# GRU sweeps in 16 bits: the negated update gate summed on TensorE, one sigmoid for gate and complement, and an eighth 16-bit sweep

**Trace summary.** How to read it: one execution, slowest core, us unless ns; L and a number is a source line. 1 busy time by engine, 2 the same in 40 slices (tenths; PEclk the granted TensorE clock), 3 DMA queues, 4 the chain that set the end, 5 groups by cost and what they waited for, 6 DMA issues and landing times.

```text
span 138.4 us, 3657 instructions; the slowest of 8 cores (137.3 to 138.4 us)
## 1 busy us (share of the span) xinstructions
PE 117.1 (85%) x1128; PEld 88.0 (64%) x1128; DVE 123.6 (89%) x509; ACT 109.0 (79%) x449; POOL 10.3 (7%) x37
## 2 busy tenths in 40 slices
PE   5568999897787879999959888988888888999990
PEld 2257999696343446896926444866766766767980
DVE  1989899999999999994699999999999999998761
ACT  4366899988889887754799999989999998785640
POOL 7600000000000000002580000000000000000000
PEclk9996899999999999999995999999999999999998
DMA  4463960000000000000000000000000000000001
GB/s 115 135 217 91 346 189 2 5 0 5 2 0 0 0 5 2 0 5 0 2 0 0 0 7 0 0 2 5 2 0 0 0 5 2 0 2 0 5 2 31
DMA packets 2472, 4.10 MB, mean 30 GB/s; under 512 B 136, under 2 KB 1552, under 8 KB 2448
## 3 DMA queue, kind: packets, MB, share of 16 engines
q1 hardware_dynamic: 2304, 3.74, 8.9%
q10 hardware_dynamic: 144, 0.08, 0.2%
HBM read 3.76 MB, written 0.07 MB: 28 GB/s over the span
## 4 chain that ended last, share of the span: by engine, by line
PE 41%; DVE 32%; issue 12%; ACT 11%; POOL 2%; DVEq 1%; POOLq 0%
PE ps L959 40%; DVE g_new L788 8%; DVE l_d L603 4%; DVE g_d L808 3%; DVE l_ig L596 3%; DVE g_rough L798 3%; DVE g_rh L779 2%; ACT g_rz L508 2%; ACT g_rz L506 2%; DVE l_h L591 2%; ACT g_cand L498 2%; ACT g_keep L509 2%; DVE l_c L616 1%; ACT l_ifo L461 1%; DVE pick_gate L566 1%
## 5 line engine op out<-in xcount | busy, mean ns | idle before, releaser
L461 ACT ACTIVATE l_ifo<-ps 128x384 f32<-128x384 f32 (+1 forms) x52 | 25.0, 482 | 0.0
L454 ACT ACTIVATE l_g<-ps 128x128 f32<-128x128 f32 (+1 forms) x52 | 14.4, 278 | 9.3 <-PE ps L959 6.6
L506 ACT ACTIVATE g_rz<-ps 128x128 f32<-128x128 f32 (+1 forms) x64 | 18.0, 282 | 4.0 <-PE ps L959 1.7
L616 DVE TENSOR_TENSOR_SCAN l_c<-l_ifo,l_c,l_ig 128x128 f32<-128x128 f32 (+1 forms) x39 | 18.6, 476 | 0.7
L498 ACT ACTIVATE g_cand<-ps 128x128 f32<-128x128 f32 (+1 forms) x64 | 18.5, 289 | 0.4 <-PE ps L959 0.2
L959 PE MATMUL ps<-warm_rhs 128*128 128x384 bf16 (+1 forms) x67 | 17.5, 365 | 1.5 <-POOL warm_rhs L378 1.5
L509 ACT ACTIVATE g_keep<-ps 128x128 f32<-128x128 f32 (+1 forms) x64 | 18.3, 286 | 0.0
L508 ACT ACTIVATE g_rz<-ps 128x128 f32<-128x128 f32 (+1 forms) x64 | 17.8, 278 | 0.2 <-PE ps L959 0.2
L459 ACT ACTIVATE l_tc<-l_c 128x128 f32<-128x128 f32 (+1 forms) x52 | 15.8, 304 | 0.6 <-DVE l_c L616 0.6
L788 DVE TENSOR_TENSOR g_new<-g_rz,g_cand 128x128 f32<-128x128 f32 (+1 forms) x64 | 15.9, 248 | 0.4 <-ACT g_cand L498 0.4
L959 PE MATMUL ps<-g_d,gu_parts 128*128 128x128 bf16 x64 | 11.4, 224 | 3.8 <-DVE g_d L808 0.6
(11 more groups left out here) (182 smaller groups left out, 289.8 us busy)
## 6 DMA issues: line engine op xcount, KB each, us to landing
w<-in_W SPq DMA_DIRECT2D x1, 1024.0 KB
rest<-in_rest SPq DMA_DIRECT2D x1, 768.0 KB, 4.6
wx_x<-in_wx_x SPq DMA_DIRECT2D x1, 320.0 KB, 3.3
wh<-in_Wh SPq DMA_DIRECT2D x1, 256.0 KB, 2.7
wx_x<-in_wx_x SPq DMA_DIRECT2D x1, 192.0 KB, 3.4
small<-in_small ACTq DMA_DIRECT2D x1, 79.5 KB, 3.5
out<-sums SPq DMA_DIRECT2D x1, 64.0 KB, 2.6
w<-in_W SPq DMA_DIRECT2D x1, 0.5 KB
```

The lines of the kernel that those rows point to most:

```text
L454: act.activation(cell[:, j, :], l_pre(j, 3), ACT.Tanh).then_inc(l_g_ready, 1)
L461: act.activation(ifo[:, j, :, :].rearrange("p g t -> p (g t)"), l_pre(j, 0, 3), ACT.Sigmoid).then_inc(l_ifo_ready, 1)
L506: act.activation(rz[:, j, 0, :], g_pre(j, 0), ACT.Sigmoid).then_inc(g_r_ready, 1)
L616: dve.tensor_tensor_scan(l_c[:, j * CH:(j + 1) * CH], ifo[:, j, 1, :], ig[:, j, :], l_c[:, j * CH - 1:j * CH] if j else 0.0, ALU.mult, ALU ...
```

**Timings so far.**

| | before |
|---|---|
| median time of 3 runs | 140.13 us (139.99 to 140.18) |
| the profiled execution's time | 140.2 us |
| its span, slowest core | 138.4 us |
| TensorE matmuls busy | 117.1 us, 85% |
| VectorE busy | 123.6 us, 89% |
| ScalarE busy | 109.0 us, 79% |
| GRU sigmoid of r (L506), each of 64 | 282 ns |
| GRU sigmoid of z (L508), each of 64 | 278 ns |
| GRU sigmoid of minus z (L509), each of 64 | 286 ns |
| scan, f32 with f32 state (L798), each of 27 | 478 ns |
| scan, 16 bits (L798), each of 21 | 499 ns |

**Computes.**

```python
# x (2, 512, 128): LSTM over 512 steps -> banded attention, layer norm -> x2
# then, with x2 as the input sequence, a GRU over 512 steps:
z = sigmoid(x_t @ W_z + h @ U_z + vz)
r = sigmoid(x_t @ W_r + h @ U_r + vr)
hh = tanh(x_t @ W + r * h @ U + vh)
h = (1.0 - z) * h + z * hh
# then a mixture of 8 experts, top 2, and the residual
```

**Change tried.**

`GRU_ROUGH` goes from 7 to 8 with 16 sweeps in all, so sweep 7 is held in 16 bits and eight f32 sweeps are left. In sweeps 2 to 7 TensorE also keeps the sum of minus z in the columns beside the sum of z, and ScalarE takes one sigmoid of 256 columns that gives z and its complement, in place of two of 128. The sum of minus z is begun in sweep 1, for each chunk, with the negated bias and the negated input weights (f32), behind a wait on the candidate of the chunk. The two negated operands are made by ScalarE during the LSTM's sweeps 8 and 9.

```diff
-GRU_ROUGH, GRU_SWEEPS = 7, 16
+GRU_ROUGH, GRU_SWEEPS = 8, 16
+TWO_GATES_FROM = 2
...
-        g_rz16 = sb("g_rz16", [128, NCH, 2, CH], F16)
-        g_keep16 = sb("g_keep16", [128, NCH, CH], F16)
+        g_rz16 = sb("g_rz16", [128, NCH, 3, CH], F16)
+        g_keep16 = g_rz16[:, :, 2, :]
...
+        def g_neg_update(j):
+            return ps[:, G_BANK + j, CH:2 * CH]
+
+        def g_both_updates(j):
+            return ps[:, G_BANK + j, 0:2 * CH]
...
+        def both_at_once(k, rough):
+
+            return TWO_GATES_FROM <= k < rough
+
+        def kept(eng, s, k0, rough):
+
+            k = k0 + s // NCH
+            if both_at_once(k, rough):
+                eng.wait_ge(g_z_ready, s + 1)
+            else:
+                eng.wait_ge(g_keep_ready, s + 1 - ((rough - TWO_GATES_FROM) * NCH if rough and k >= rough else 0))
...
                         act.wait_ge(g_z_pre, s + 1)
-                        act.activation(rz[:, j, 1, :], g_pre(j, 1), ACT.Sigmoid).then_inc(g_z_ready, 1)
-                        act.activation(keep[:, j, :], g_pre(j, 1), ACT.Sigmoid, scale=-1.0).then_inc(g_keep_ready, 1)
+                        if both_at_once(k, rough):
+                            act.activation(g_rz16[:, j, 1:3, :].rearrange("p g t -> p (g t)"), g_both_updates(j),
+                                           ACT.Sigmoid).then_inc(g_z_ready, 1)
+                        else:
+                            act.activation(rz[:, j, 1, :], g_pre(j, 1), ACT.Sigmoid).then_inc(g_z_ready, 1)
+                            act.activation(keep[:, j, :], g_pre(j, 1), ACT.Sigmoid, scale=-1.0).then_inc(g_keep_ready, 1)
...
+            def input_negative():
+                act.wait_ge(rest_in, 16)
+                act.activation(gx_neg[:, :], gx[:, D:2 * D], ACT.Copy, scale=-1.0).then_inc(neg_ready, 1)
+
+            def pick_negative():
+                act.wait_ge(gates_picked, 1)
+                act.activation(pick_neg[:, :], pick_gate[:, GRU_BIAS + 1, :], ACT.Copy, scale=-1.0).then_inc(neg_ready, 1)
...
-                            rough_change(k, rough, g_pre(j, g), gu_parts, gu_neg, g, new[:, lo:lo + CH],
-                                         old[:, lo:lo + CH] if k > 1 else None).then_inc(gate_pre, 1)
+                            ins = rough_change(k, rough, g_pre(j, g), gu_parts, gu_neg, g, new[:, lo:lo + CH],
+                                               old[:, lo:lo + CH] if k > 1 else None)
+                            if g == 1 and both_at_once(k, rough):
+                                ins = mm(g_neg_update(j), gu_neg[:, D:2 * D], new[:, lo:lo + CH])
+                                if k > TWO_GATES_FROM:
+                                    ins = mm(g_neg_update(j), gu_parts[:, 0, D:2 * D], old[:, lo:lo + CH])
+                            ins.then_inc(gate_pre, 1)
...
+                    if rough and NCH <= s < 2 * NCH:
+
+                        i = (s + 1) % NCH
+                        pe.wait_ge(neg_ready, 2)
+                        pe.wait_ge(g_cand_ready, s - 2)
+                        mm(g_neg_update(i), bias_parts[:, :], pick_neg[:, :])
+                        mm(g_neg_update(i), gx_neg[:, :], x2T[:, i * CH:(i + 1) * CH])
```

More of the change, by code:

```diff
@@ L72, in recurrent_kernel @@
         FIRST_COLS = 4 * D + CH
+        BROWS = 96
         wx_x = sb("wx_x", [128, 4 * D + T])
@@ L90, in recurrent_kernel @@
         u_neg = sb("u_neg", [128, D])
+        gx_neg = sb("gx_neg", [128, D])
+        pick_neg = sb("pick_neg", [BROWS, CH], BF16)
         gu_rest = sb("gu_rest", [128, 2 * D])
         gu_parts = sb("gu_parts", [128, PARTS, 3 * D], BF16)
-        BROWS = 96
         bias = small[0:BROWS, BIAS:BIAS + D]
@@ L189, in g_pre @@
         def g_pre(j, g):
-            return ps[:, j, 0:CH] if g == 0 else ps[:, G_BANK + j, (g - 1) * CH:g * CH]
+            return ps[:, j, 0:CH] if g == 0 else ps[:, G_BANK + j, 2 * (g - 1) * CH:(2 * g - 1) * CH]
+        def g_neg_update(j):
+            return ps[:, G_BANK + j, CH:2 * CH]
+        def g_both_updates(j):
+            return ps[:, G_BANK + j, 0:2 * CH]
         def g_guess(j):
@@ L224, in recurrent_kernel @@
         cond_rows_ready, cond_rows_sum = sem("cond_rows_ready"), sem("cond_rows_sum")
-        prep_step = sem("prep_step")
+        prep_step, neg_ready = sem("prep_step"), sem("neg_ready")
         warm_ready, warm_set = sem("warm_ready"), sem("warm_set")
         pool_step, consts_ready = sem("pool_step"), sem("consts_ready")
-        setup_step = sem("setup_step")
+        setup_step, gates_picked = sem("setup_step"), sem("gates_picked")
         lstm_bias_ready = sem("lstm_bias_ready")
@@ L444, in _, with lstm @@
             act.dma_start(small[:, :], t_in["small"]).then_inc(small_in, 16)
-            def lstm(k0, n, rough=0, beside=None):
+            def lstm(k0, n, rough=0, beside={}):
                 for s in range(n + LAG):
                     k, j = k0 + s // NCH, s % NCH
-                    if beside and s == n + LAG - 1:
-                        beside()
+                    if s in beside:
+                        beside[s]()
                     ifo, cell = (l_ifo16, l_g16) if k < rough else (l_ifo, l_g)
@@ L531, in _ @@
             act.activation(wx16[:, 0:2 * D], wx[:, 0:2 * D], ACT.Copy).then_inc(wx16_ready, 1)
-            lstm(0, LSTM_SWEEPS * NCH, LSTM_ROUGH, lambda: take_qkv(0))
+            def input_negative():
[4 more added lines that the diff above has]
+                act.activation(pick_neg[:, :], pick_gate[:, GRU_BIAS + 1, :], ACT.Copy, scale=-1.0).then_inc(neg_ready, 1)
+            lstm(0, LSTM_SWEEPS * NCH, LSTM_ROUGH, {(LSTM_ROUGH + 2) * NCH: input_negative, (LSTM_ROUGH + 3) * NCH: pick_negative,
+                                                    LSTM_SWEEPS * NCH + LAG - 1: lambda: take_qkv(0)})
             attention(1)
@@ L565, in _ @@
             for g in range(NBIAS):
-                dve.tensor_scalar(pick_gate[:, g, :], zeros[:, :], 0.0, gate_rows[:, g:g + 1], ALU.mult, ALU.add)
+                ins = dve.tensor_scalar(pick_gate[:, g, :], zeros[:, :], 0.0, gate_rows[:, g:g + 1], ALU.mult, ALU.add)
+            ins.then_inc(gates_picked, 1)
             dve.wait_ge(first_in, 16)
@@ L793, in new_state @@
                     keep, new, h = (g_keep16, g_new16, g_rough[k % 3]) if k < rough else (g_keep, g_new, g_h)
-                    dve.wait_ge(g_keep_ready, s + 1)
+                    kept(dve, s, k0, rough)
                     dve.wait_ge(g_new_ready, s + 1)
@@ L1191, in gru @@
                         if k:
-                            pe.wait_ge(g_keep_ready, s)
+                            kept(pe, s - 1, k0, rough)
                             if 1 < k <= rough:
```

**Predicted.** VectorE and ScalarE both bound settled 16-bit GRU sweeps, VectorE the f32 ones. 140.13 - 1.16 - 0.2 + 0.2 + 0.2 = 139.2 us, put at 139.1 us for a shorter low clock, range 138.5 to 139.7.

**After the run.** The kernel now needs 0.68% less time.

The changed kernel takes 139.13 us in the median of 5 runs (138.60 to 139.83), against 140.01 us in the median of 5 runs of the kernel before: a ratio of 0.9932, with a 95% interval of 0.9914 to 0.9951, so it is faster by 0.7 to 1.2 us. A ratio can differ from the quotient of the two medians by up to 0.001. The profiled execution took 139.83 us, with a span of 138.0 us on its slowest core.

What follows compares the result with a forecast made beforehand.

Steps and rivals of the forecast that it cites:

- The exchanged sweep: In the GRU, the eighth 16-bit sweep: one sweep of 3.92 us becomes one of 2.76 us, minus 1.16 us.
- The added matmuls: GRU sweep 2: TensorE gets eight matmuls per chunk instead of six, at granted clock 0.60, losing about 0.2 us.
- the last f32 matmul ahead of sweep 2: GRU sweep 1: f32 matmuls of about 0.28 us mostly fit TensorE's idle time, but the last costs 0.2 us.
- more work in sweep 1 might shorten the low clock: GRU sweep 1: added work may shorten the low clock, taking the forecast from 139.2 to 139.1 us.
- The one sigmoid: GRU 16-bit sweeps: takes a 0.29 us ScalarE operation from each chunk; counted as 0.2 us gained.
- VectorE's three operations set the pace of settled sweeps: GRU settled 16-bit sweeps: VectorE's three operations still need about 0.69 us a chunk, so little comes of one sigmoid.
- the early sweeps' excess of 0.5 us: Early 16-bit GRU sweeps take 2.87, 2.92 and 2.98 us, 0.5 us in all above 2.76; 0.2 us counted as recoverable.
- the way to a slower kernel: GRU sweeps 2 to 5 stay at 1.2 GHz: 2.2 us, plus 0.4 us for sweep 1, so 141.6 us; slower 0.06.

**Why the time came out as it did, and where the prediction was right.**

The prediction said 139.1 us, range 138.5 to 139.7, and 139.13 us was measured. The main cause is the one it named: a GRU sweep held in 16 bits (2.76 us) instead of f32 (3.85 us). The rest of the sum came out near by luck, as told at the end of this section. Distances are between the scans of the first chunk of two sweeps, in the trace. The terms, one by one:

**The exchanged sweep** was put at minus 1.16 us and is minus 1.09 us. A 16-bit sweep takes 2.76 us as forecast. The f32 sweep takes 3.85 us, not the 3.92 us got by multiplying a chunk of 0.98 us by four, because the first chunk's scan starts from a constant and is shorter. With the eighth 16-bit sweep alone, and nothing else of the change, the GRU was 0.81 us shorter: the 1.09 us less a new stall of 0.27 us. In timed runs that kernel took 139.24 us, against 140.01 us before and 139.13 us with the whole change.

**The added matmuls** are the step that failed. The prediction took the low clock around 73 to 76 us as given and charged 0.2 us for seven to eight matmuls a chunk at 1.2 GHz, and 0.2 us more for the last f32 matmul ahead of sweep 2. It only mentioned that more work in sweep 1 might shorten the low clock, and took 0.1 us off. In fact the low clock disappears in this stretch on all eight cores: on core 6 TensorE was busy 1.73 us of the 3 us up to 72 us before, and is busy 2.42 us after. Neither loss shows: from sweep 0 to 1 it is 3.52 us against 3.53, from 1 to 2 it is 2.79 against 2.87, and from 2 to 3 it is 2.72 against 2.92, the last two together 0.28 us shorter. The proof is a kernel without the new sums and the one sigmoid: with eight 16-bit sweeps and five matmuls of zeros per chunk in sweep 1 the clock stays at 2.4 GHz and the GRU takes 54.29 us, where the changed kernel takes 54.27 us, and the eight sweeps without the filler 54.58 us.

In the kernel before, the starts of matmuls of 128 columns lie 0.11 us apart at 1.2 GHz (73.76, 73.87 and 73.98 us on core 6) and about 0.055 us at 2.4 GHz (83.95, 84.01 and 84.06 us). The Trainium skill, "TensorE: Matmul & The Clock Gate", Part 1, states 106.7 ns and 55.6 ns for these two states; with 0.11 and 0.055 us this trace agrees.

**The one sigmoid** was put at minus 0.2 us. Its size is minus 0.40 us if the added matmuls are taken as given (with them and two sigmoids the GRU took 54.67 us), and that only pays for them: they delay the sum of z, and with two sigmoids a sweep then takes up to 2.87 us in place of 2.76 us. That ScalarE sets this pace is read from its starts, which follow each other without a pause in 0.69 to 0.72 us a chunk; no run tests it by itself. Against plain 16-bit sweeps at full clock, as the kernel with the zero matmuls has them, the pair of matmuls and sigmoid gives nothing measurable. That VectorE's three operations set the pace of settled sweeps, as the prediction held, fits this: such a sweep takes 2.75 to 2.77 us with one sigmoid and with two, and VectorE is busy 5.96 of 6.00 us. So the prediction was right that little would come of it. Of the early sweeps' excess of 0.5 us that it hoped to recover in part by ScalarE, 0.28 us was due to TensorE's clock. The other 0.2 us, from sweep 3 to 4, stayed (2.97 us against 2.98) and is a gap between two operations of VectorE, described in the last section.

**The stall** of 0.27 us wasn't forecast: from sweep 9 to 10 it is 4.12 us, where it is 3.85 us in kernels with seven 16-bit sweeps. It comes with the eighth 16-bit sweep: it is there in every kernel that has eight and in neither that has seven.

The sum for the GRU is minus 1.09, minus 0.28, plus 0.27, which makes minus 1.10 us; minus 1.12 was measured. The prediction's minus 1.0 came near it by luck: it held 0.4 us of losses that didn't occur, 0.2 us of gain from the one sigmoid that isn't there, 0.1 us for the clock instead of 0.28, and no stall, and these errors cancel. In timed runs the change is minus 0.9 us; that the forecast 139.1 us met 139.13 us also has to do with the kernel before, which took 140.01 us in these runs and not the 140.13 us that the prediction started from. Of the way to a slower kernel, the clock at 1.2 GHz through sweeps 2 to 5, no core showed anything.

**What to carry to other kernels.**

Before pricing added TensorE work, look at the granted clock of the stretch just behind it: where TensorE sits idle in part and the clock then falls, more matmuls can cost nothing and give time back, and here twenty filler matmuls did the same as useful ones. Count an operation saved by the distance between starts, not by its duration, and only on the engine that sets the pace. Compare variants by a repeated mark inside the stretch, on every core, when the whole time varies with something that the change doesn't touch.

**What else the runs showed of the hardware.**

Between two operations of VectorE that nothing visible holds apart, the same gap appears at the same place on every core. In the changed kernel (timeline of VectorE, core 6):

```profile
96.65 0.48 DVE L832 TENSOR_TENSOR_SCAN g_h<-g_keep,g_h,g_new 128x128 f32<-128x128 f32 x1
97.30 0.29 DVE L822 TENSOR_TENSOR g_new<-g_rz,g_cand 128x128 f32<-128x128 f32 x1 [0.17 <-ACT g_rz L532]
```

and with the eighth sweep alone:

```profile
97.39 0.48 DVE L798 TENSOR_TENSOR_SCAN g_h<-g_keep,g_h,g_new 128x128 f32<-128x128 f32 x1
98.04 0.29 DVE L788 TENSOR_TENSOR g_new<-g_rz,g_cand 128x128 f32<-128x128 f32 x1 [0.16 <-issue]
```

The normal distance from scan to product is 0.40 us; here it is 0.65 us. The profile blames ScalarE in one and issue in the other, and the tanh that the product reads had started at 96.56 us in the changed kernel and lasted 0.28 us, so it was done before the gap: the named releaser isn't the cause. A similar gap stands in sweep 3 of every kernel traced here, so that the distance from sweep 3 to 4 is 2.97 us in the changed kernel and not 2.76. A transfer of about 8 KB of the instruction queue follows each gap after 0.55 to 0.7 us, but such transfers also occur where there is no gap. That the loading of instructions causes it was not tested and stays open. The Trainium skill, "Runtime: NRT & Kernel Launch", section on instruction fetch mechanics, says that sequential prefetch is hidden behind the pace of issue; a gap at fixed places of unrolled code, if it is of this kind, would be an exception, and no run here settles it.
